# A fused two-layer transformer: reordered wave attention, integer weights scaled on VectorE, down projection by 128 tokens

## What was changed

Four things change. In the wave stage GpSimd issues the gathers of groups 0 and 1 before the first normalization, and those of group 2 before the first deposits. VectorE's chain that builds the convolution kernels is cut at its step 24: the rest runs after the rows of group 0, and the second group's experts and statistics come ahead of the first group's keys and values. The scaling of the three integer matrices by 1/127 goes from GpSimd (all three in group 5) to VectorE (one each in groups 2, 3 and 4). In the last stage the down projection takes 128 tokens (32 of each of the 4 sequences) at a time, three times a group, instead of 96, four times; the residual is added in 12 pieces of 32 partitions x 256 instead of 2 of 96 x 512.

```diff
--- before.py
+++ after.py
@@ -1812,15 +1812,20 @@
         loads = [(wqk, "wqk"), (bias_kv, "bias_kv"), (biasqg, "biasqg"), (wout, "wout4"), (bout, "bout")]
         raws = [(wg, "wg_i"), (wu, "wu_i"), (wd, "wd_i")]
 
+        built_count = [0]
+
+        def built_step(v, ins):
+            built_count[0] += 1
+            ins.then_inc(built, 1)
+            v.wait_ge(built, built_count[0])
+
         def kernels_vector(v):
 
             vec = nc.vector
-            n = [0]
+            n = built_count
 
             def chain(ins):
-                n[0] += 1
-                ins.then_inc(built, 1)
-                v.wait_ge(built, n[0])
+                built_step(v, ins)
 
             col = sp_
             damp = pw[:, 1:2]
@@ -1856,6 +1861,15 @@
             chain(vec.reciprocal(cst[:, 2:3], cst[:, 1:2]))
             chain(vec.tensor_scalar(cb, cx[:, 1].unsqueeze(2).broadcast_to([NH, NH, DM]), cst[:, 2:3], None, ALU.mult))
             assert n[0] == CB_AT
+
+        def kernels_vector_rest(v):
+
+            vec = nc.vector
+            n = built_count
+
+            def chain(ins):
+                built_step(v, ins)
+
             v.wait_ge(act_built, 4)
             chain(vec.tensor_tensor(arg, env, turns, ALU.mult))
             chain(vec.tensor_scalar(turns, arg, -1.0, None, ALU.mult))
@@ -2131,6 +2145,11 @@
                         rc.wait_drained(v, g, 4 + k)
                     v.sem_inc(f_made, 1)
 
+                def dequantize(n):
+                    v.wait_ge(raw_loaded, 16 * len(raws))
+                    dst = raws[n][0]
+                    vec.tensor_scalar(dst, dst.bitcast(I32), float(np.float32(1.0 / 127.0)), None, ALU.mult)
+
                 def output(g):
                     v.wait_ge(bout_added, g + 1)
                     for j in range(2):
@@ -2148,13 +2167,14 @@
                 experts_in(0)
                 first.vector_stats(v, 0)
                 first.vector_rows(v, 0)
+                kernels_vector_rest(v)
+                experts_in(1)
+                first.vector_stats(v, 1)
                 v.wait_ge(w4_loaded, 16 * len(loads))
                 keys_values(0)
-                experts_in(1)
-                first.vector_stats(v, 1)
+                first.vector_rows(v, 1)
                 deposits(0)
                 queries(0)
-                first.vector_rows(v, 1)
                 v.wait_ge(h_back, 16 * (G - 2))
                 for g in range(G):
                     if g > 0:
@@ -2174,6 +2194,8 @@
                     field(g)
                     if g + 2 < G:
                         first.vector_rows(v, g + 2)
+                    if 2 <= g < 2 + len(raws):
+                        dequantize(g - 2)
                 output(G - 1)
                 second.vector_rows(v, G - 1)
 
@@ -2258,12 +2280,12 @@
                     nc.gpsimd.tensor_tensor(qg, rq, gq, ALU.mult).then_inc(qg_ready, 1)
 
                 gather(pool, 0, range(GB))
+                gather(pool, 1, range(GB))
                 first.pool_rstd(pool, 0)
-                gather(pool, 1, range(GB))
                 first.pool_rstd(pool, 1)
+                gather(pool, 2, range(GB))
                 deposits(0)
                 queries(0)
-                gather(pool, 2, range(GB))
                 pool.wait_ge(w4_loaded, 16 * len(loads))
                 for g in range(G):
                     if g + 3 < G:
@@ -2279,17 +2301,13 @@
                         first.pool_rstd(pool, g + 2)
                     if g + 1 < G:
                         queries(g + 1)
-                    if g == G - 3:
-
-                        pool.wait_ge(raw_loaded, 16 * len(raws))
-                        for dst, n in raws:
-                            nc.gpsimd.tensor_scalar(dst, dst.bitcast(I32), float(np.float32(1.0 / 127.0)), None,
-                                                    ALU.mult)
                 second.pool_rstd(pool, G - 1)
 
 
         fin = Space(arena, late.at, ARENA)
-        hid = fin.take([P, 2, KF, GT])
+        THIRDS = ((0, 1), (2,))
+        TT = T // 3
+        hid = fin.take([P, 2, KF, 3, GB, TT])
         sg = fin.take([P, 2, GT])
         hid_ready, rows_ready = sem("hid_ready"), sem("rows_ready")
         ru = ring(0, 4, 2 * KF)
@@ -2316,12 +2334,12 @@
                         m = 2 * (s % 2) + j
                         gg = i + s // 2
                         rd.wait_free(pe, gg, m)
-                        for bb in range(2):
-                            b = 2 * j + bb
+                        for third in THIRDS[j]:
+                            at = third % 2 * D
                             for c in range(KF):
-                                last = nc.tensor.matmul(rd.bank(m)[0:T, bb * D:(bb + 1) * D],
-                                                        hid[:, s % 2, c, b * T:(b + 1) * T], wd[:, c, :],
-                                                        start=(c == 0), stop=(c == KF - 1))
+                                last = nc.tensor.matmul(rd.bank(m)[:, at:at + D],
+                                                        hid[:, s % 2, c, third].rearrange("p b t -> p (b t)"),
+                                                        wd[:, c, :], start=(c == 0), stop=(c == KF - 1))
                         rd.fill(last, m)
 
                 up(0, 0)
@@ -2357,8 +2375,10 @@
                         m = 2 * c + 1
                         v.wait_ge(ru.drained[(m - 1) % 4], ru.before(g, m - 1) + 1)
                         ru.wait_filled(v, g, m)
-                        ru.drain(nc.vector.tensor_tensor(hid[:, s % 2, c, :], sg[:, c % 2, :], ru.bank(m)[:, 0:GT],
-                                                         ALU.mult), m)
+                        ru.drain(nc.vector.tensor_tensor(
+                            hid[:, s % 2, c].rearrange("p j b t -> p b j t"),
+                            sg[:, c % 2, :].rearrange("p (b j t) -> p b j t", b=GB, j=3),
+                            ru.bank(m)[:, 0:GT].rearrange("p (b j t) -> p b j t", b=GB, j=3), ALU.mult), m)
                         v.wait_ge(ru.drained[m % 4], ru.before(g, m) + 1)
                         v.sem_inc(hid_ready, 1)
 
@@ -2367,9 +2387,13 @@
                     for j in range(2):
                         m = 2 * s + j
                         rd.wait_filled(v, i, m)
-                        rows = h[:, g, 2 * j:2 * j + 2, :]
-                        rd.drain(nc.vector.tensor_tensor(rows, rows, rd.bank(m)[0:T, :].rearrange("p (b d) -> p b d", b=2),
-                                                         ALU.add), m)
+                        for third in THIRDS[j]:
+                            at = third % 2 * D
+                            for b in range(GB):
+                                rows = h[third * TT:(third + 1) * TT, g, b, :]
+                                last = nc.vector.tensor_tensor(rows, rows, rd.bank(m)[b * TT:(b + 1) * TT, at:at + D],
+                                                               ALU.add)
+                        rd.drain(last, m)
                     for j in range(2):
                         v.wait_ge(rd.drained[2 * s + j], rd.before(i, 2 * s + j) + 1)
                     v.sem_inc(rows_ready, 1)
```

## What the kernel has to compute

```python
h = h + ffn0(_layernorm(h))        # mixture of experts, top 2 of 8
h = h + wave_attention(_layernorm(h))
h = h + ffn1(_layernorm(h))

# wave attention, 16 heads of 16
q_feat = elu(q) + 1; k_feat = elu(k) + 1
deposit = k_feat * v
kernels = exp(-alpha * t) * cos(omega * t + phi)
kernels = kernels / clip(sum(abs(kernels)), 1e-08)
convolved = causal_convolution(deposit, kernels)        # by FFT
field_c = einsum('ij,bjgd->bigd', softmax(field_coupling), convolved)
out = (q_feat * field_c * sigmoid(gate_raw)) @ Wout.T + bout

# ffn1, weights are int32, scaled by 1/127
gate = x @ (w_gate / 127).T; up = x @ (w_up / 127).T    # 256 -> 768
y = (silu(gate) * up) @ (w_down / 127).T                # 768 -> 256
```

## The kernel as it stood

| | |
|---|---|
| time, median of 3 runs | 1916.43 us (1913.88 to 1918.82) |
| profiled execution | 1924.67 us, span 1922.7 us |
| TensorE busy over the span | 1628.9 us (85%) |
| VectorE, ScalarE, GpSimd busy | 793.1, 850.1, 710.3 us |
| wave stage, first load issue to the last stage's first matmul | about 1425 to 1708.7 us |
| last stage | 1708.7 to 1922.7 us |

### One profiled run, no edit

One profiled execution on the slowest core, in us unless ns is written; L12 is line 12 of the kernel. 1 busy time (PEld: TensorE's weight loads), 2 busy tenths in 40 slices (PEclk: granted clock), 3 DMA queues, 4 the chain that ended last, 5 costly groups with the idle time before them and its releaser, 6 DMA issues. The chain is left out here.

```text
span 1922.7 us, 37325 instructions
## 1 busy us (share of the span) xinstructions
PE 1628.9 (85%) x11488; PEld 1199.2 (62%) x11489; DVE 793.1 (41%) x2099; ACT 850.1 (44%) x3258; POOL 710.3 (37%) x782
## 2 busy tenths in 40 slices
PE   7479999999968887778517999999955999679999
PEld 5346666666645665556407999999953555456666
DVE  6645666666644555565420000000024666531111
ACT  1147677777728666666203444444432444211110
POOL 3545656565524355555521111111114664500000
PEclk9789999999978878887658999999986999789999
DMA  5322222222200002010116545455545110000000
GB/s 180 130 77 60 59 58 57 61 58 57 59 16 14 30 18 73 27 68 17 61 60 229 181 177 189 175 184 189 174 122 144 35 34 17 0 1 9 16 16 25
DMA packets 77437, 151.88 MB, mean 79 GB/s; under 512 B 27009, under 2 KB 60097, under 8 KB 68881
## 3 DMA queue, kind: packets, MB, share of 16 engines
q1 hardware_dynamic: 67424, 134.23, 22.2%
q0 software_dynamic: 7760, 13.54, 2.2%
q10 hardware_dynamic: 2176, 3.15, 0.4%
HBM read 101.42 MB, written 17.98 MB: 62 GB/s over the span
## 5 line engine op out<-in xcount | busy, mean ns | idle before, releaser
L1621 PE MATMUL bank<-arena 128*128 128x128 f32 x1760 | 207.2, 277 | 0.0
L1621 PEld LDWEIGHTS bank<-arena 128*128 128x128 f32 x1760 | 202.7, 194 | 0.1
L1633 PE MATMUL bank<-arena 128*128 x880 | 198.9, 380 | 0.0
L1407 ACT ACTIVATE arena<-bank,arena 96x96 f32<-96x96 f32 x512 | 163.8, 347 | 64.8 <-DVE arena L1165 60.4
L766 POOL TENSOR_TENSOR arena<-arena 128x384 f32<-128x384 f32 x128 | 127.1, 999 | 170.5 <-PE bank L544 102.5
L420 ACT ACTIVATE arena<-bank,arena 96x96 f32<-96x96 f32 x512 | 164.4, 336 | 55.4 <-DVE arena L411 53.8
L1704 DVE TENSOR_TENSOR arena<-bank,arena 128x256 f32<-128x256 f32 x55 | 23.3, 424 | 392.2 <-PE bank L1633 392.2
L1589 POOL DMA_INDIRECT arena<-norm_rows,arena x55 | 52.4, 953 | 356.0 <-DMA arena<-token_list 356.0
L1633 PEld LDWEIGHTS bank<-arena 128*128 128x128 f32 x880 | 163.4, 191 | 19.7
L1738 ACT ACTIVATE arena<-bank,arena 128x128 f32<-128x128 f32 x440 | 125.4, 368 | 92.0 <-PE bank L1621 92.0
L1345 POOL TENSOR_TENSOR arena<-arena 96x384 f32<-96x384 f32 x128 | 104.5, 826 | 128.6 <-DVE arena L1169 126.1
(11 more groups left out here) (225 smaller groups left out, 3056.8 us busy)
## 6 DMA issues: line engine op xcount, KB each, us to landing
arena<-in_W1b SPq DMA_DIRECT2D x55, 1028.0 KB, 4.7
arena<-arena SPq DMA_DIRECT2D x512, 48.0 KB, 2.0
arena<-in_W SPq DMA_DIRECT2D x8, 1024.0 KB, 5.7
expert_rows<-arena SPq DMA_DIRECT2D x55, 128.0 KB, 1.7
arena<-in_patches SPq DMA_DIRECT2D x8, 768.0 KB, 4.3
arena<-arena ACTq DMA_DIRECT2D x8, 384.0 KB, 2.9
arena<-arena SPq DMA_DIRECT2D x8, 384.0 KB, 2.8
norm_rows<-arena SPq DMA_DIRECT2D x8, 384.0 KB
```

The lines of the kernel that those rows point to most:

```text
L1407: last = nc.scalar.activation(prob2[:, s, b, :], rs.bank(n)[0:T, b * T:(b + 1) * T], ACT.Exp, bias=mx2[:, s, b:b + 1], accum_out=sm2[:, s, ...
L1621: last = nc.tensor.matmul(r1.bank(m)[:, j * P:(j + 1) * P], W1s[:, s % AHEAD, at:at + P], xT[:, s % 2, k, :], start=(k == 0), stop=(k == K ...
L1633: last = nc.tensor.matmul(r2.bank(s)[:, 0:D], midT[:, s % 2, k, :], W2[:, bass.ds(e, 1), k, :], start=(k == 0), stop=(k == KH - 1))
```

## Measured

New time over old: 0.9834, so faster.

The changed kernel took 1890.59 us (median of 4 runs, 1880.95 to 1894.95) beside 1917.62 us for the kernel before (median of 4, 1913.88 to 1929.63). The ratio is 0.9834, 95% interval 0.9802 to 0.9866: 1.3% to 2.0% faster, 26 to 38 us; the medians differ by 27.0 us. The profiled execution took 1894.95 us, its span is 1893.1 us (1922.7 before).

A forecast was written before the change was run, and what follows sets the result against it. The prediction took TensorE to bound the last stage and a chain through five engines the wave stage; 19 - 1.5 + 14 + 10 = 41 to 42 us off 1916.4 gave 1875 us, range 1862 to 1893.

The forecast's parts named there:

- Down projection: Last stage: eight groups need 288 matmul instructions instead of 384, 19 us less, all on the path.
- VectorE's last additions: Last stage: 12 additions of about 0.42 us, 5 us a turn; only the last turn shows them, about 1.5 us more.
- The rate of a like matmul with 128 weight columns: Last stage: 0.226 us per instruction, from a like pass of 880 taking 198.9 us.
- Scaling: Wave stage: GpSimd's three passes go, and with them TensorE's 10.76 us stand; net 14 us.
- the half clock behind it: Wave stage, behind TensorE's stand at the scaling: a turn at half clock goes too, estimated 4 us.
- VectorE's own passes: Wave stage, scaling on VectorE: perhaps 1 to 1.7 us each, falling where it waits for TensorE.
- Start: Start of the wave stage: second group gathered directly behind the first; net 9 us, perhaps 3 more by the clock.
- GpSimd's deposits: Start of the wave stage: they follow eight gathers of about 1.23 us; the first convolution waits for them until about 1474.
- The step that failed: Start of the wave stage: Toeplitz store, issued some 13 us later, should land near 1466, its read near 1471.
- a better clock: Start of the wave stage: perhaps 3 us more beyond the net 9 us; the sum took 10 for the start.
- The strongest way to a slower end: Last stage: narrower gaps and denser matmuls cost clock; at 0.8, 45 us or more back, about 1920 us; slower 0.02.

## Review

### Why the prediction was right, and where it was not

The forecast was 1875 us, 41 us below the kernel before, range 1862 to 1893; 1890.6 us was measured, 26 to 38 us below. Direction and range held; the gain came out smaller than forecast. The main cause of the measured outcome is the two large parts: in the profiles the last stage lost 18.9 us through the down projection by 128 tokens, and the stretch around the scaling lost 14.0 us because GpSimd's passes over the integer weights were gone. A loss of 6.75 us stands against them, in groups that the forecast took as unchanged.

1. Down projection: 96 matmul instructions fewer were forecast to save 19 us and VectorE's last additions to give back 1.5 us. Right. The last stage fell from 213.97 to 195.10 us, 18.9 us; with this part alone in the old kernel it took 194.9 us and the kernel 0.9866 of its time. The rate of a like matmul with 128 weight columns, 0.226 us, carried over: 0.220 us, so the instructions save 84.0 - 63.3 = 20.7 us. VectorE's 12 additions take 5.16 us a group, as forecast, and hide behind TensorE; after the last matmul of the kernel they are in sight and give back 1.9 us.

2. Scaling: 14 us were forecast, 10.8 us of TensorE's wait and 4 us for the half clock behind it, less a little for VectorE's own passes. Right in the mechanism: from the convolution of group 5 to that of group 7 the kernel went from 67.06 to 53.09 us, and with this part alone to 53.11 us. The wait of 10.76 us is gone, and so is the half clock of the convolution behind it (2.86 us instead of 5.28). One pass of VectorE took 0.94 us and fell inside the output projection, where VectorE had time. That the size agrees to a tenth is luck: in this stretch two output projections of the changed kernel ran 5.35 us, at half clock for a part, and where they ran 3.67 us, in the changed kernel with its chain in one piece, the stretch took 49.73 us, 17.3 us less than before. With the half clock in the old wave stage too, the scaling was worth 13.5 us (66.56 to 53.09 us); between the two kernels whose waits ahead of the projections were filled with repeated transposes, 15.1 us (64.83 to 49.73 us). The page SBUF — State Buffer of the Trainium skill, section "Who interferes with whom", has VectorE's `tensor_scalar` in its two-port mode and GpSimd exclude each other for a whole instruction. The trace agrees in kind: four rows that take 2.85 us at this place of the changed kernel lasted 14.21 us beside GpSimd's three passes of 12.26 us together.

3. Start: 9 us were forecast for the earlier gathers of the second group, up to 12 with the clock, and 10 stood in the sum. Too large: 6.2 us came, and 6.5 us with this part alone. Two of its steps held. Counted from the first gather, VectorE took up the second group's experts after 29.9 us, where the forecast had them there by about 30, and GpSimd's deposits were ready after 49.1 us, as forecast. The step that failed is the store of the convolution kernels to DRAM (the Toeplitz pattern) and its read back. The forecast was that the store, issued some 13 us later, "should land near 1466 and its read near 1471", which is 41 and 46 us behind the first gather; they landed after 44.1 and 50.0 us. TensorE's wait ended with the read, at 1478.0 us, not with the deposits (1477.1 us). The store took 14.9 us, and the forecast had left it some 11.5 us without a row for that. In the kernel before it took 23.7 us, and behind the loads the core moved 91 to 99 GB/s for 7 us, which its trace already showed; in the changed kernel it moved 91 to 100 GB/s for some 10 us. Issuing the store 12.4 us earlier, with VectorE's work ahead of it in one piece, moved its end by 0.9 us only. Cutting in two VectorE's chain of steps that builds these kernels brought nothing: VectorE would have waited 6.1 us for the first gather anyway. Of the microsecond that the sum took for a better clock nothing came either: the first convolution took 5.27 us, before 5.28.

4. The groups between had no term in the forecast, as their work is unchanged. That is the step that failed most: from convolution 1 to 5 they took 109.25 us instead of 102.50, since in each of them the output projection ran 5.35 us instead of 3.67, part of it at 1.2 GHz. The price of a lower clock was looked for in the last stage alone. No edit of the wave stage is needed for it: with the down projection changed alone, and the wave stage as it was, the same groups took 27.32 us each as well. In four further executions, three of the changed kernel (in one of them the start was shifted by 2 us as well) and one of the kernel before, the wait of 0.86 us ahead of the projection was filled, by doing TensorE's last four transposes three times; all four had 25.6 us groups. Of the seven profiled executions of kernels without that filling, five show the half clock; the one of the kernel before, from which the forecast was made, was one of the two that don't. Against the old wave stage at half clock (288.80 us), the changed one gained 18.8 us, which with 18.9 us of the last stage makes 37.7 us. With the wait filled in both kernels the profiles differ by 41 us. So the forecast's sum was nearly that of two executions in the same clock pattern, and the profile pair that was measured was not such a pair. A second measurement of the changed kernel, 27 to 48 us below the kernel before, holds the 41 us as well.

5. The rest: 3.2 us of the two spans' difference, against the changed kernel, lie ahead of the first gather, in code that is the same. The length of that stretch varied from 1418.3 to 1428.0 us over eleven profiles.

The strongest way to a slower end, a lower clock in the last stage, didn't come: the granted clock is 1.00 from 1720 to 1880 us. A clock loss came in the stage before it.

Open is what decides the half-clock pattern: the execution, or something in which the kernels differ. Only two kernels were profiled twice, the changed one and the changed one with the wait filled, and each had its own pattern both times. If the kernel decides, the 6.75 us are a side effect of the change, and one that each of its three parts brought by itself as well: all three kernels with one part alone had groups of 27.32 us. With the wait filled, the clock stayed up in four executions of four, and the changed kernel took 0.9761 (0.9731 to 0.9790) of the time before, instead of 0.9834 (0.9802 to 0.9866) in one measurement and 0.9804 (0.9749 to 0.9859) in the other. But group 0's projection, with nothing filled right ahead of it, followed the same division, so the filling is not shown to be the whole cause.

### What to carry to other kernels

A forecast by differences needs to know in which clock pattern the profile stands: where a phase repeats with a short gap in it, look whether its matmuls run at 1.2 or 2.4 GHz, and price the other pattern too (here 1.68 us a group). When a wait is shortened, ask what ends it next, and price a DMA that comes to stand behind the others by the rate that the trace shows for it once they are through (here some 92 GB/s). Large passes on GpSimd beside VectorE cost twice here, in GpSimd's time and in VectorE's (12.26 and 14.21 us): put such passes where VectorE is idle, piece by piece, if it does them four times faster (0.94 against 4.09 us).

### What the runs showed of the hardware that was not expected

Nearly the same work may be granted different clocks. TensorE was busy 1.07 us of 2.60 us ahead of the output projection in the kernel before and 1.08 us of 2.61 us in the changed one; behind it the granted clock was 1.00 in the one and 0.68 in the other. And the pattern holds once it is there: four groups in a row with 27.31 us, or four with 25.63 us, in all eleven profiles, never a mix of both between convolutions 1 and 5. One place later it can end: with the down projection changed alone, output projections 1 to 4 took 5.35 us and projection 5 took 3.66 us, with the same matmuls and the same idle times on TensorE (0.69 and 0.85 us) ahead of it as ahead of projection 4 (0.69 and 0.84 us). The page TensorE: Matmul & The Clock Gate of the Trainium skill, section "What's actually happening", says that the activity monitor runs free of the kernel, so that one kernel may change its clock at different points in different runs. These runs neither bear that out nor speak against it: the two kernels that were profiled twice had the same pattern in their groups both times.

While the store of 1152 KB from 16 partitions ran behind the loads, with only the third group's gathers beside it at its end, the core moved 91 to 100 GB/s, where the loads ahead had run at 240 to 440 GB/s; its short rows or its few partitions may be the reason, which was not tried. From the rates by slice of the changed kernel's start (1.3 us each, beginning at 1427 us), the run of some 92 GB/s is that stretch; the second row is the start of the kernel before (1.4 us each, beginning at 1424 us):

```profile
GB/s 6 20 176 337 286 314 405 281 264 281 250 247 257 247 244 263 241 260 250 275 305 427 394 441 229 100 92 92 92 93 92 92 91 237 228 249 228 143 2 0
```
```profile
GB/s 23 54 275 281 258 413 306 251 233 241 262 249 247 255 252 272 265 269 399 410 399 312 141 92 97 99 91 97 289 237 164 253 26 0 0 0 0 0 0 0
```
